# TensorE's step of norms, recurrence or gate, moved from the end of a slot to its middle

### What is the reference?

```python
h = _L0_tok_ref(x, ...)
h = h + _L0_attn_ref(_layernorm(h, axis=-1), ...)
h = h + _L0_ffn_ref(_layernorm(h, axis=-1), ...)
...
# _L0_attn_ref
h = _layernorm(x, ln_w, ln_b)
h = h @ W_in.T
xg, v = jnp.split(h, 2, axis=-1)
...
vc = jax.lax.conv_general_dilated(v.transpose(0, 2, 1), conv_w, ...)
v = vc.transpose(0, 2, 1) + conv_b
...
Be = v.astype(jnp.complex64) @ Bn.T
_, states = jax.lax.associative_scan(_binop_diag, (L_el, Be), axis=1)
y = (states @ Cc.T).real
out = jax.nn.gelu(xg, approximate=False) * y
return out @ W_out.T + b_out + r
...
# _L0_ffn_ref
logits = jnp.einsum('bsh,he->bse', x, gate_w) + gate_b
topk_vals, topk_idx = jax.lax.top_k(logits, K)
...
h = jax.nn.relu(jnp.einsum('bsh,ehf->bsef', x, w1) + b1)
expert_out = jnp.einsum('bsef,efh->bseh', h, w2) + b2
return jnp.einsum('bseh,bse->bsh', expert_out, weights)
```

### What does the change do?

TensorE's matmuls of the slot's steps are issued between the two halves of the expert's work, ahead of `first(u, 1)`, instead of behind `second(u - 1, [2, 3])`. The streams of the other engines, all data and all semaphores stay as they are.

```diff
                     first(u, 0)
                 if has_unit(u - 1):
                     second(u - 1, [0, 1])
+                for p, k in steps(s):
+                    step(p, k)
                 if has_unit(u):
                     first(u, 1)
                 if has_unit(u - 1):
                     if (u - 1) % E == 0:
                         start((u - 1) // E)
                     second(u - 1, [2, 3])
-                for p, k in steps(s):
-                    step(p, k)
                 if s == 6:
                     pe.wait_ge(experts.loaded, experts.loads * DMA)
```

### What did one profiled run look like?

How to read it: one execution, slowest core, us unless ns; L and a number is a source line. 1 busy time by engine, 2 the same in 40 slices (tenths; PEclk the granted TensorE clock), 3 DMA queues, 4 the chain that set the end, 5 groups by cost and what they waited for, 6 DMA issues and landing times. The chain is left out here.

```text
span 3087.6 us, 60607 instructions
## 1 busy us (share of the span) xinstructions
PE 2925.8 (95%) x19562; PEld 2255.0 (73%) x19562; DVE 2225.2 (72%) x7474; ACT 2115.3 (69%) x6298; POOL 1704.7 (55%) x2809
## 2 busy tenths in 40 slices
PE   5899999999999999999999999999999599999999
PEld 3676776777777777777777777776677277777778
DVE  4777777788878888878787888888886355555554
ACT  3666666777777777777777777776676366666664
POOL 5677777666766666666766666666666211101010
PEclk9999999999999999999999999999999699999999
DMA  2000000000000000000000000000000100000000
GB/s 61 8 7 8 8 7 7 5 1 22 1 2 1 1 1 2 22 2 1 2 1 2 1 1 1 1 1 2 1 1 1 28 4 8 8 8 8 8 8 11
DMA packets 23130, 21.16 MB, mean 7 GB/s; under 512 B 3754, under 2 KB 19746, under 8 KB 22818
## 3 DMA queue, kind: packets, MB, share of 16 engines
q1 hardware_dynamic: 20770, 13.10, 1.5%
q0 software_dynamic: 2048, 4.20, 0.9%
HBM read 13.09 MB, written 4.19 MB: 6 GB/s over the span
## 5 line engine op out<-in xcount | busy, mean ns | idle before, releaser
L443 POOL TENSOR_SCALAR lay_probs<-lay_probs,lay_inverse 128x256 f32<-128x256 f32 (+1 forms) x2048 | 889.4, 455 | 681.9 <-DVE lay_inverse L708 666.2
L896 ACT ACTIVATE lay_probs<-lay_probs,lay_least 128x256 f32<-128x256 f32 (+1 forms) x2048 | 903.4, 442 | 466.2 <-DVE lay_least L699 466.1
L699 DVE CUSTOM_DVE_ANT_0 lay_probs<-lay_ps_unit,lay_mask 128x256 f32<-128x256 f32 (+1 forms) x2048 | 589.9, 353 | 58.3 <-PE lay_ps_unit L506 56.6
L713 DVE COPY lay_probsT<-lay_ps_unit 128x512 f32<-128x512 f32 x512 | 351.4, 687 | 182.3 <-PE lay_ps_unit L531 179.9
L506 PEld LDWEIGHTS lay_ps_unit<-lay_K,lay_Q 64*128 64x128 f32 x4096 | 334.6, 187 | 129.7 <-issue 91.8
L506 PE MATMUL lay_ps_unit<-lay_K,lay_Q 64*128 64x256 f32 (+1 forms) x4096 | 409.3, 338 | 12.1 <-DVE lay_probsT L713 12.1
L896 ACT ACTIVATION_READ_ACCUMULATOR lay_probs<-lay_probs,lay_least 128x1 f32 x2048 | 382.6, 187 | 0.0
L433 POOL TENSOR_TENSOR lay_hidden_lo<-lay_hidden,lay_hidden_hi 128x512 fp32r<-128x512 f32 x256 | 324.3, 1287 | 22.3 <-ACT lay_hidden_hi L889 22.3
L409 POOL TENSOR_TENSOR lay_O_lo<-lay_O,lay_O_hi 128x512 fp32r<-128x512 f32 x256 | 330.2, 1290 | 0.7 <-ACT lay_O_hi L918 0.7
L550 PE MATMUL lay_ps_head<-lay_probsT,lay_V 128*64 128x256 f32 x2048 | 324.9, 396 | 0.9 <-DVE lay_probsT L713 0.9
L1375 PEld LDWEIGHTS fus_ps_y<-all_expert_w,fus_hidden 128*128 128x128 f32 x2048 | 266.5, 191 | 20.5
(11 more groups left out here) (279 smaller groups left out, 6437.3 us busy)
## 6 DMA issues: line engine op xcount, KB each, us to landing
out<-fus_total SPq DMA_DIRECT2D x16, 256.0 KB, 2.3
first_raw<-in_L_tok_W SPq DMA_DIRECT2D x8, 256.0 KB, 4.8
first_raw_q<-in_L_tok_Wq SPq DMA_DIRECT2D x4, 256.0 KB, 2.7
first_raw_k<-in_L_tok_Wk SPq DMA_DIRECT2D x4, 256.0 KB, 3.0
first_raw_v<-in_L_tok_Wv SPq DMA_DIRECT2D x4, 256.0 KB, 3.8
first_raw_o<-in_L_tok_Wo SPq DMA_DIRECT2D x4, 256.0 KB, 4.6
all_expert_w<-in_L_ffn_w SPq DMA_DIRECT2D x1, 1024.0 KB, 5.3
all_expert_w<-in_L_ffn_w SPq DMA_DIRECT2D x8, 128.0 KB, 4.7
```

Source lines behind the costliest of these rows:

```text
L443: gp.tensor_scalar(probs[k % 2][:, a:b], probs[k % 2][:, a:b], inverse[k % 2][:, q:q + 1], 1.0, ALU.mult, ALU.mult)\
L699: dve.tensor_tensor_reduce(out=probs[k % 2][:, a:b], in0=unit_ps[k % 2][h][:, own:own + width], in1=mask[:, 2 * P - width:2 * P], scale=SC ...
L713: dve.tensor_copy(probsT[k % 2][:, 0:4 * P], unit_ps[k % 2][0][:, :]).then_inc(turned_out[0], 1)
L896: act.activation(own, own, ACT.Exp, bias=least[k % 2][:, q:q + 1], scale=-1.0, accum_out=sums[k % 2][:, q:q + 1]).then_inc(exped, 1)
```

### How fast was the old version?

| what | value |
|---|---|
| time, median of 3 runs | 3085.84 us (3085.26 to 3086.33) |
| the profiled execution, its own time | 3089.49 us |
| its span | 3087.6 us |
| TensorE busy, whole span | 2925.8 us (95%) |
| ScalarE busy, whole span | 2115.3 us (69%) |
| VectorE busy, whole span | 2225.2 us (72%) |
| TensorE busy from 2700 to 2800 us | 96.45 of 100 us, granted clock 1.00 |
| ScalarE, VectorE, GpSimd busy there | 62.69, 56.55, 9.58 us |

### What did the forecast say?

TensorE was taken to set the end: 3.5 + 1.2 + 1.7 - 0.2 = 6.2 us a period, about 87 us more over 14 periods, giving 3173 us, between 3135 and 3215 us in 8 cases of 10; slower 0.93.

### What happened to the run time?

Change in run time: +3.9%.

The changed kernel takes 3206.59 us (3203.53 to 3207.59) against 3086.07 us for the kernel before: a ratio of 1.0388, 95% interval 1.0372 to 1.0405, slower by about 120 us. The profiled execution has a span of 3201.6 us against 3087.6 us.

A forecast was written before the change was run, and what follows sets the result against it.

The forecast's parts named there:

- Slot 6's wait for ScalarE's ReLU: From slot 4, ScalarE's 8.3 us chain to slot 5's first ReLU outlasts TensorE's three half units, 4.8 us: 3.5 us new wait.
- The copy of v too late for slot 4: Middle of slot 4: the step's input copy of v comes about 1.2 us late, since VectorE adds the finished unit first.
- The product too late for slot 0: Middle of slot 0: the product ends 1.5 us late, plus 0.2 us as the unit before ends later; 1.7 us.
- Slot 1's earlier logarithm: Slot 1: the logarithm starts 1.55 us earlier, but without the step's time to cover it gives back 0.2 us at most.
- the first of the forecast: Stage that changes: TensorE has almost no idle time and sets the end, so every new wait in a slot is paid in full.

### Why the time came out above the forecast: the waits came, and the clock was not in the sum

The main cause of the 120 us is slot 4 of the eight-slot period. With its two steps (12 and 4) alone put back at the slot's end, the kernel took 3110.80 us in place of 3206.59; with those two alone in the middle it took 3170.96 us. In a changed slot ScalarE's second ReLU waits for TensorE matmuls that come behind the step, and ScalarE's part of the step stands behind that ReLU. So the step's TensorE time, which used to run while ScalarE worked, runs while ScalarE idles (4.32 us idle in slot 4), and ScalarE's work comes afterwards with nothing to cover it.

Point by point. Beside the idle time that the rows show, each point gives the delay of TensorE's next work against an even flow. In an even flow the next group of matmuls starts 0.81 us after the start of eight second-layer matmuls (0.89 us where a step comes next, 0.99 us for the product's matmul, behind the transpose of the routing weights). At the head of slot 6, for example, the eight start at 2734.81 us, the first layer would be due at 2735.62 and starts at 2739.28.

- Slot 6's wait for ScalarE's ReLU was forecast at 3.5 us new. It measured 3.42 us of idle time, a delay of 3.66 us. With only step 4 (2.2 us of matmuls) put back behind the expert's work, and step 12's late input left in place, this wait fell to 0.84 us and the kernel took 3136.06 us, 70.5 us less than with the whole change. Right in cause and size.
- The copy of v too late for slot 4 was forecast at 1.2 us and measured 1.13 us of idle time, a delay of 1.29 us. Right.
- The product too late for slot 0 was forecast at 1.7 us. The idle time is 0.89 us before the transpose of the routing weights plus 0.30 us before the product's matmul, 1.19 us; the delay of the product's matmul is 1.55 us. Right in cause; the rows name the routing weights first, then the product.
- Slot 1's earlier logarithm was forecast to give back 0.2 us at most. It gave 0.67 us: slot 3's wait fell from 1.22 to 0.55 us. Under-sized.
- The step that failed is the first of the forecast, that every new wait is paid in full: the sum took a wait as its length and no more, but the long one costs its length and then some. The sum had 6.2 us a period, 87 us in 14 periods; a period measured 8.20 us more (47.89 against 39.69). After the 3.42 us of idle time the granted clock is 0.50, the 1.2 GHz level, for 3.15 us of work in one period and about 6.8 us in the next. With that wait filled by twelve matmuls of no use, the clock stayed at 1.00 and the kernel took 3174.60 us, 32.0 us less.

The sum closes with these numbers. The four delays make 3.66 + 1.29 + 1.55 - 0.67 = 5.83 us a period, and with the wait filled a period was 5.79 us longer than before (45.48 against 39.69). Against all runs of the kernel before, a median of 3088.71 us, the loss is 117.9 us: 32.0 us are the half clock, 85.9 us are the waits and the pipeline that runs empty at them. 14 periods at 5.8 us make 81 us of these, and by subtraction the other 5 us lie outside of the 14, where only some steps stand beside experts. That the forecast of 3173 us comes within 2 us of the kernel with the filled wait is in part luck: its 6.2 us a period was 0.4 us too much, and these 5 us were not in it.

The Trainium skill, page "TensorE: Matmul & The Clock Gate", section "HAM oscillation — how this bites in real kernels", tells of loops in which each idle gap throws the clock to 1.2 GHz for the work behind it, and prices the cost at half of the throttled time. The trace agrees: half of 3.15 and of 6.8 us is 1.6 and 3.4 us, on average 2.5 us a period, and the filled wait saved 2.4 us a period.

ScalarE's exposed chain holds two table loads of 1.28 us, one for the logarithm and one for the exponential. The Trainium skill, page "ScalarE: Activation LUTs", section "What ACT_TABLE_LOAD costs", gives about 1283 ns for one, which the trace of the changed kernel shows. The Trainium skill, page "ScalarE: Activation LUTs", section "Table sets: the hidden batching unit", says that one set holds both functions, so that the two need only one load; no run here shows it.

### What carries over to other kernels?

When two engines pass work back and forth, look at what the follower's stream has ahead of the moved result: an earlier result is worth little if the consumer must first finish something that the moved work now delays (slot 1's earlier logarithm gave back 0.67 us, slot 4's earlier steps cost a wait of 3.42 us). The measure is the work that covers a chain, not the order of results: here three matmul pairs of 2.2 us in the right place were worth 70.5 us. And price a long idle gap of TensorE above its length: 3.42 us of idle time cost 2.4 us more on average in work at half clock, while after gaps of 0.4 to 1.2 us in these runs the clock stayed at 1.00.

### What was not expected of the hardware?

The same 3.42 us of idle time was followed by 3.15 us of work at half clock in one period and by about 6.8 us in the next, in turn; in the second case the first 0.69 us behind the wait still ran at 1.00. Twelve matmuls of 3.0 us in that wait, with 0.67 us of idle time left, kept the clock at 1.00.
